# Two six-layer stacks of local attention and FFN: another order of the work inside a slot of the pipeline

## What was changed

It changes the order of pieces on four engines and the order of the projections; no piece is added, dropped or resized.

- Projections: the second group's queries are projected third, ahead of the first group's values. The values keep their bank (`bank_t`) and the wait that goes with it.
- TensorE: the first scores of the next `a` are made at the end of the slot, between the third and the fourth transpose of queries and keys; both parts of the output product stand together; the third transpose stands behind the means.
- ScalarE: the masks are filled behind the last values; the last values behind the second output copy; the squares and the deviation of the FFN's norm each one place further ahead of the query and key copies; the second probabilities behind the third fill.
- VectorE: the FFN's norm at the slot's end (it stood at the next slot's start); the second shift of the scores ahead of the FFN's output; the first square sums and the first output sums ahead of the second rotation, the third rotation ahead of the second square sums.
- GpSimd: the third turn ahead of the first key norm; the first scaling of the scores at the slot's end.

```diff
-FILLS = [("q", 0), ("k", 0), ("v", 0), ("q", 1), ("k", 1), ("v", 1)]
+FILLS = [("q", 0), ("k", 0), ("q", 1), ("v", 0), ("k", 1), ("v", 1)]
...
-        fill_bank = [bank_p[0], bank_p[1], bank_t, bank_p[0], bank_p[1], bank_p[0]]
+        fill_bank = [bank_p[0], bank_p[1], bank_p[0], bank_t, bank_p[1], bank_p[0]]
...
-                elif i == 2:
+                elif i == 3:
                     if s % STREAMS:
                         pe.wait_ge(pt_done, count(2, s - 1, 0))
                 else:
-                    pe.wait_ge(prod_done, count(8, s, 2 * (i - 3) + 1))
+                    pe.wait_ge(prod_done, count(8, s, (1, None, 3, 5)[i - 2]))
...
 # TensorE
-                    if a is not None:
-                        scores(a, 0)
                     if f is not None:
                         hidden(f)
...
                         out_product(a, 0)
                         keep_clock(pe, 4 * alone, SPARE_STACK)
+                        out_product(a, 1)
                     if p is not None:
                         transpose_qk(p, 0)
-                    if a is not None:
-                        out_product(a, 1)
-                    if p is not None:
                         transpose_qk(p, 1)
-                        transpose_qk(p, 2)
                     if a is not None:
...
                         means(a, 0)
...
                         means(a, 1)
...
                     if p is not None:
+                        transpose_qk(p, 2)
+                        scores(p, 0)
                         transpose_qk(p, 3)
...
 # ScalarE
                         fill(p, 1)
+                        fill(p, 2)
                     if a is not None:
                         probs_out(a, 1)
                     if p is not None:
-                        fill(p, 2)
                         fill(p, 3)
+                        fill(p, 4)
+                    if a is not None:
+                        out_out(a, 0)
+                    if p is not None:
+                        norms(p, 0)
+                    if a is not None:
+                        out_out(a, 1)
+                    if p is not None:
+                        fill(p, 5)
                     if a is not None and (a + 1) % STREAMS:
                         fill_masks(a)
                     if p is not None:
-                        fill(p, 4)
-                    if a is not None:
-                        out_out(a, 0)
-                    if p is not None:
-                        norms(p, 0)
-                        fill(p, 5)
-                    if a is not None:
-                        out_out(a, 1)
-                    if p is not None:
+                        norms(p, 1)
                         qk_out(p, 0)
-                        norms(p, 1)
+                    if a is not None:
+                        ffn_square(a)
+                    if p is not None:
                         qk_out(p, 1)
                     if a is not None:
-                        ffn_square(a)
+                        ffn_deviation(a)
                     if p is not None:
                         qk_out(p, 2)
                     if a is not None:
-                        ffn_deviation(a)
                         act.preload_act_table_set("gelu_and_others")
...
 # VectorE
-                    if f is not None:
-                        normalize(f)
                     if a is not None:
                         score_maxima(a, 0)
                         shift_scores(a, 0)
...
                         score_maxima(a, 1)
+                        shift_scores(a, 1)
                     if f is not None:
                         ffn_out(f)
-                    if a is not None:
-                        shift_scores(a, 1)
                     if p is not None:
                         rotate(p, 0)
+                        square_sums(p, 0)
+                    if a is not None:
+                        out_sums(a, 0)
+                    if p is not None:
                         rotate(p, 1)
                     if a is not None:
-                        out_sums(a, 0)
-                    if p is not None:
-                        square_sums(p, 0)
-                    if a is not None:
                         out_norm(a, 0)
                     if p is not None:
+                        rotate(p, 2)
                         square_sums(p, 1)
-                        rotate(p, 2)
                     if a is not None:
                         out_sums(a, 1)
...
                         residual(a)
+                        normalize(a)
...
 # GpSimd
-                        scale_scores(a, 0)
                         scale_scores(a, 1)
...
                         turn(p, 1)
+                        turn(p, 2)
                         norm_keys(p, 0)
-                        turn(p, 2)
                         turn(p, 3)
                         norm_keys(p, 1)
+                        scale_scores(p, 0)
```

More of the change, by code:

```diff
@@ L1379, in _ @@
                     if p is not None:
-                        fill(p, 2)
                         fill(p, 3)
-                    if a is not None and (a + 1) % STREAMS:
-                        fill_masks(a)
-                    if p is not None:
                         fill(p, 4)
@@ L1393, in _ @@
                     if p is not None:
+                        fill(p, 5)
+                    if a is not None and (a + 1) % STREAMS:
+                        fill_masks(a)
+                    if p is not None:
+                        norms(p, 1)
                         qk_out(p, 0)
-                        norms(p, 1)
-                        qk_out(p, 1)
                     if a is not None:
@@ L1399, in _ @@
                     if p is not None:
+                        qk_out(p, 1)
+                    if a is not None:
+                        ffn_deviation(a)
+                    if p is not None:
                         qk_out(p, 2)
                     if a is not None:
-                        ffn_deviation(a)
                         act.preload_act_table_set("gelu_and_others")
@@ L1559, in _ @@
                         score_maxima(a, 1)
+                        shift_scores(a, 1)
                     if f is not None:
                         ffn_out(f)
-                    if a is not None:
-                        shift_scores(a, 1)
                     if p is not None:
                         rotate(p, 0)
-                        rotate(p, 1)
+                        square_sums(p, 0)
                     if a is not None:
@@ L1569, in _ @@
                     if p is not None:
-                        square_sums(p, 0)
+                        rotate(p, 1)
                     if a is not None:
```

## What the kernel has to compute

```python
for i in range(6):
    x = attn_layer(shift_tokens(x), Wqkv[i], q_scale[i], k_scale[i], Wo[i]) + x
    x = ffn_layer(shift_tokens(x), ln_g[i], ln_b[i], W1[i], b1[i], W2[i], b2[i]) + x

def attn_layer(x, ...):       # 16 heads of 64
    q, k, v = split(x @ Wqkv)
    q, k = l2norm(q) * qs, l2norm(k) * ksc
    q, k = rotary(q), rotary(k)
    return local_attention(q, k, v) @ Wo   # windows of 32, each sees itself and the one before

def ffn_layer(x, ...):
    a, gate = split(layernorm(x) @ W1 + b1)
    return a * gelu(gate) @ W2 + b2
```

## The kernel as it stood

| | |
|---|---|
| median of 3 runs | 788.58 us (785.49 to 789.57) |
| profiled execution | 789.08 us |
| its span, slowest core | 786.9 us (cores 776.9 to 786.9) |
| TensorE busy | 670.2 us, 85% |
| VectorE busy | 605.9 us, 77% |
| ScalarE busy | 559.1 us, 71% |
| GpSimd busy | 346.7 us, 44% |
| granted TensorE clock, slowest core | 0.828 |

### Profiler output for the unedited kernel

How to read it: one execution, slowest core, us unless ns; L and a number is a source line. 1 busy time by engine, 2 the same in 40 slices (tenths; PEclk the granted TensorE clock), 3 DMA queues, 4 the chain that set the end, 5 groups by cost and what they waited for, 6 DMA issues and landing times.

```text
span 786.9 us, 25546 instructions; the slowest of 8 cores (776.9 to 786.9 us)
## 1 busy us (share of the span) xinstructions
PE 670.2 (85%) x9009; PEld 484.8 (62%) x9009; DVE 605.9 (77%) x2656; ACT 559.1 (71%) x1724; POOL 346.7 (44%) x707
## 2 busy tenths in 40 slices
PE   5789999999998977877877877786999999999997
PEld 2466666666666656665665655653666666666666
DVE  4577777777774499999999999955677777777773
ACT  3477877787785656777777777733677887887773
POOL 2454545454546444334334334313545454545440
PEclk9999999999999955555555555558899999999999
DMA  6845444545454020100100100002335363535320
GB/s 154 210 102 138 111 135 113 140 110 137 110 137 147 1 62 2 55 28 28 56 27 29 55 28 29 1 1 74 83 102 148 106 158 92 147 99 139 80 54 8
DMA packets 48179, 67.60 MB, mean 86 GB/s; under 512 B 9770, under 2 KB 28326, under 8 KB 48052
## 3 DMA queue, kind: packets, MB, share of 16 engines
q1 hardware_dynamic: 48052, 65.98, 31.0%
HBM read 41.73 MB, written 0.26 MB: 53 GB/s over the span
## 4 chain that ended last, share of the span: by engine, by line
DVE 31%; issue 25%; PE 20%; POOL 13%; ACT 6%; SPq 2%; DMA 2%; POOLq 0%; DVEq 0%; ACTq 0%
DVE fac L563 9%; POOL turned L1618 8%; DVE poly L559 5%; PE bank_p L1078 4%; DVE res L594 4%; PE bank_t L1170 3%; POOL diff L1612 3%; DVE prod L1454 2%; PE bank_p L1093 2%; DVE poly L553 2%; DVE res L629 2%; PE bank_o L728 2%; POOL turned L1624 1%; SPq L976 1%; PE bank_m L1182 1%
## 5 line engine op out<-in xcount | busy, mean ns | idle before, releaser
L728 PE MATMUL bank_o<-terms,ones 128*128 128x28 f32 x482 | 150.8, 404 | 50.2 <-POOL terms L888 49.9
L728 PEld LDWEIGHTS bank_o<-terms,ones 128*128 128x128 f32 x482 | 120.6, 311 | 84.4 <-POOL terms L888 79.1
L1618 POOL TENSOR_TENSOR turned<-prod 128x512 f32<-128x512 f32 x96 | 120.4, 1275 | 51.4 <-DVE prod L1454 51.4
L1078 PE MATMUL bank_p<-wqkv,xs 128*128 128x512 f32 x240 | 122.8, 626 | 6.0 <-DVE prod L1454 3.3
L888 POOL TENSOR_TENSOR terms<-fac 128x12 f32<-128x12 f32 x254 | 55.5, 218 | 133.8 <-DVE fac L563 129.0
L1612 POOL TENSOR_TENSOR diff<-diff,rnorm 128x512 f32<-128x512 f32 x48 | 50.0, 1042 | 125.3 <-DVE diff L1482 125.3
L1450 DVE TENSOR_TENSOR prod<-bank_p,rots 128x512 f32<-128x512 f32 x96 | 65.7, 684 | 33.1 <-ACT sq L1292 32.8
L1624 POOL TENSOR_TENSOR turned<-turned,rnorm 128x512 f32<-128x512 f32 x48 | 50.0, 1042 | 74.1 <-ACT rnorm L1300 70.8
L770 ACT ACTIVATE res<-res 128x1 f32<-128x1 f32 x256 | 51.9, 203 | 41.2 <-DVE res L594 12.7
L1292 ACT ACTIVATE sq<-bank_p 128x512 f32<-128x512 f32 x96 | 56.9, 592 | 27.0 <-PE bank_p L1078 24.8
L1078 PEld LDWEIGHTS bank_p<-wqkv,xs 128*128 128x128 f32 x240 | 42.6, 195 | 51.6 <-issue 28.9
(11 more groups left out here) (245 smaller groups left out, 1506.2 us busy)
## 6 DMA issues: line engine op xcount, KB each, us to landing
v<-v_rows SPq DMA_DIRECT2D x360, 65.0 KB
wqkv<-in_w_qkv SPq DMA_DIRECT2D x36, 512.0 KB, 4.8
v<-gram_rows SPq DMA_DIRECT2D x14, 512.0 KB
wo<-in_w_o SPq DMA_DIRECT2D x12, 512.0 KB, 5.4
w<-in_w SPq DMA_DIRECT2D x12, 341.0 KB
scale_in<-in_scales SPq DMA_DIRECT2D x12, 128.0 KB, 3.3
w<-in_w SPq DMA_DIRECT2D x12, 128.0 KB
w<-in_w SPq DMA_DIRECT2D x12, 42.5 KB
```

The lines of the kernel that those rows point to most:

```text
L728: pe.matmul(bank_o[t % 2][:, 0:ROW], (g.f2_ones if border else g.ones)[:, :], g.terms[:, t, :], start=True, stop=True).then_inc(coef_full, 1)
L1078: pe.matmul(fill_bank[i][:, :], xs[:, HALF * j:HALF * j + HALF], wqkv[:, p, at:at + GROUP], start=True, stop=True).then_inc(proj_full, 1)
L1618: pool.tensor_tensor(turned[:, n, :], prod[:, n % 2, 0, :], prod[:, n % 2, 1, :], ALU.add).then_inc(turned_done, 1)
```

## Expected

Nothing saturated: short waits between engines, closed by ScalarE's stretch from output copy to gelus and VectorE's from gated products to layer input. 0.67 + 0.28 - 0.25 = 0.70 us a slot, 22 slots, 15 us: 804 us, range 786 to 816.

## Measured

The kernel now needs 2.0% more time.

| | before | changed |
|---|---|---|
| median | 788.30 us (4 runs, 785.49 to 789.57) | 803.52 us (4 runs, 801.64 to 805.77) |
| ratio, 95% interval | | 1.0199 (1.0161 to 1.0237) |
| profiled execution | 789.08 us | 805.77 us |
| spans of the cores | 776.9 to 786.9, mean 782.3 us | 790.3 to 803.6, mean 795.3 us |
| granted TensorE clock of the cores | 0.824 to 0.832 | 0.825 to 0.838 |

What follows compares the result with a forecast made beforehand.

Steps and rivals of the forecast that it cites:

- The masks and the last values overfill ScalarE's stretch, the gelus come 0.67 us later: ScalarE, second output copy to first gelu: 1.62 us of work moved in against 0.95 us idle, gelus about 0.67 us later.
- The score shift delays the next projections by 0.28 us: VectorE, ahead of the new layer input: second score shift (0.69 us) against 0.41 us idle, next projections 0.28 us later.
- 0.25 us come back: Per slot: output product without a transpose in its middle, second queries turned earlier, first scores not awaiting last keys: 0.25 us.
- The first maximum stands directly behind the normalization and still does: First maximum keeps its place directly behind the normalization; stated as a reservation to the gains, which got 0.25 us a slot.
- 22 slots: Slots with both an attention and a projection, 11 in each stack, charged 0.70 us each: 15 us; scan unchanged.

Runs made afterwards that it cites:

- the kernel with only the other half of the change: Kernel before with the change's output product, transpose, first-score, ScalarE slot-end, second score shift and norm moves, without the middle reordering: 790.26 us, ratio 1.0026.

## Review

### Why the time came out as predicted, and which steps of the prediction did not hold

The time, 803.5 us against 804, and the cost of a slot, 0.59 us against 0.70, came out as forecast. The way to them held only in part: the largest cost was not in the prediction; of its own two costs, one came out smaller and from another piece, and the other at a third of its size; and what came back was almost twice what it said. That these errors cancelled, and the sum came so near, is luck.

- **Main cause, not foreseen: a held-up clamp, 0.55 us a slot.** The change moved GpSimd's third turn (the sum of the two products of a rotation, 128x512, 1.27 us) ahead, so that it runs when VectorE clamps the first square sums (128x16 elements). The clamp reads two operands in SBUF, and took 0.755 us in the median instead of 0.12 us, in 185 of 192 slots; it ended 0.03 us after the turn. Behind it stands the second output norm, and with that the output product and the residual. With the clamps left out of the changed kernel the shortest slots, those that nothing disturbs, fell from 19.70 to 19.15 us, 0.05 us above those of the kernel before treated alike, and the kernel from 803.5 to 796.4 us. With the turn alone put back the first clamp fell to 0.17 us, but the second clamp met the moved turn and rose from 0.20 to 0.75 us, and the slot gained only 0.07 us. With nothing but the middle of the slot reordered (the turn, the rotations and square sums, the third projection), the kernel took 796.1 us, 0.48 us a slot more than before. The Trainium skill, SBUF — State Buffer, § SBUF: two separate sides, says of this that VectorE and GpSimd share a pair of ports as an exclusive lock, which an instruction of VectorE with two inputs in SBUF takes against a GpSimd operation that reads SBUF; whichever starts first keeps it for its whole instruction, and the other blocks fully. By that rule, the trace agrees: the clamp waited for the whole of what was left of the turn, which had begun first, and the turn's own 1.27 us did not grow. VectorE's square sums, with one input in SBUF, kept their 0.67 us beside the same turns. No run gave the clamp one SBUF input alone, so that its second input is the reason rests on that page and on this comparison; that it is held up beside the turn is measured.
- **"The masks and the last values overfill ScalarE's stretch, the gelus come 0.67 us later": too large, and put down to the wrong piece.** From the output copy to the gelus it was 0.18 us more (6.90 against 6.72 us), and from the deviation to the gelus 0.48 us more (2.60 against 2.12 us). But what stood in their way was the second query copy behind the deviation, which the prediction mentioned and charged nothing for. The masks fill time in which ScalarE would have waited for TensorE's means of the FFN's norm. With the masks ahead of them or not, the squares begin 0.03 us behind the end of the first means, and with the masks and the score shift both put back the gelus stayed at 2.60 us behind the deviation, and the slot gained 0.10 us, all of it ahead of the first rotation, where the masks do not stand. The query copy alone was not put back, so its share is read from timelines: it is in the trace of the kernel with only the other half of the change, and absent where only the middle was reordered.
- **"The score shift delays the next projections by 0.28 us": right on VectorE, nearly hidden.** The layer input did come later, by 0.29 us. But the projection stands on TensorE behind a transpose of probabilities, which waits for the exponential behind the gelus and came late by the same 0.48 us. The two waits end almost together, so the second adds little: the 0.10 us that came back with masks and shift at their old places are its share, as far as two pieces put back together can tell.
- **"0.25 us come back": the term was too small.** From the second output norm to the next deviation the slot got 0.46 us shorter. The product in one go was the main part: before, a transpose of queries stood between its halves, and the time from the start of the first half to the end of the second fell from 2.39 to 2.01 us.
- **"The first maximum stands directly behind the normalization and still does": right in what it was used for.** The earlier first scores gained the slot nothing. From the deviation to the first maximum it was 1.19 us before and 0.93 us after in the median, but the gelus came later, not earlier.
- **22 slots: right.** The scan kept its length to within 1 us. The 20 whole slots of a core grew by 12.2 us, the mean span of the cores by 13.1 us, and the slowest core's time by 15.2 us. 22 x 0.59 = 13 us, so the mean is as it should be. The 2 us beyond it are of the slowest core: in the profiled execution it had 8.4 us of time above the undisturbed slot where the mean core had 5.1 (before the change 6.2 and 4.7). Most of that time lies in slots in which TensorE ran out of instructions and stopped for up to 1.5 us, until the next block of 256 had come in.

What failed as a method was to cost the moved pieces only on their own engine. The prediction had no term for GpSimd's order nor for VectorE's middle, where the pieces are the same in number and size. One of them was not the same in time once GpSimd ran beside it.

### What to carry to other kernels

When an order on GpSimd is changed, look up which VectorE instructions with two SBUF inputs now fall beside a GpSimd operation: here even one of 0.12 us waited until that operation had ended, and held all behind it. Removing the instruction took the stall away (the factor went into the scale of the next logarithm; its floor of 1e-24 was left out, which a kernel must be able to afford). Swapping GpSimd's order back only moved the stall to the next clamp. To take away only the second SBUF input was not tried. And before a piece moved into a busy stretch is charged, ask which wait ends last there: 1.0 us of masks moved into ScalarE's end of the slot cost nothing that could be seen, while one copy of 0.6 us between the deviation and the gelus cost 0.5 us there.

### What the runs showed of the hardware that was not expected

- A VectorE `scalar_tensor_tensor` on 128x16 f32, both inputs in SBUF, took 0.12 us beside an idle GpSimd, and up to 0.79 us beside a GpSimd `tensor_tensor` of 1.27 us that had begun earlier; the end was 0.03 us behind that of the GpSimd operation. VectorE's instructions that read a PSUM bank (output norm, rotation products, 0.68 us) or a single SBUF tile (square sums, 0.67 us) kept their time beside the same GpSimd operations. The same stall was there before the change, at the second clamp of a slot: in all 192 slots it ended 0.03 us behind the end of a turn, with 0.20 us in the median and over 0.3 us in 56.
- Inside bursts of 64 small matmuls with no wait between them TensorE stopped now and then for 0.14 to 1.54 us, in 38 of 160 slots of the changed kernel; such slots took 20.59 us in the mean, the others 19.75 us. In eight kernels each of the 378 stops ended 1.2 to 1.7 us after a 16 KB packet of the DMA queue of kind "instruction", and all lay at the same place modulo 256 in TensorE's instructions: the engine had run out of instructions. Kernels that differ by one or two pieces moved or left out had from 1.9 to 6.5 us a core of time above the undisturbed slot in such slots, a spread of 4.6 us, a third of what the change itself cost. The profile puts such a wait down to "issue".
